# A first layer norm with x loaded whole and ahead of the weights, two tiles of statistics at once, and turned tiles copied by ScalarE

## The diff under test

The load of x is no longer by tiles through four buffers: `p0_x` holds all 16 tiles, and five loads (of 2, 2, 4, 4 and 4 tiles) fill it without waiting for anything. SyncE issues the first two, then the eight vectors and `maa_w1`, then the other three, then the ten small loads of the two later layers. GpSimd issues the small weights as before, but waits for the fourth load of x before it issues `w_k`, `w_r`, `w_v` and `w_g`. Statistics are made for a pair of tiles: one sum over 128x2048 elements, two squares, and one each of the 128x2 operations. VectorE normalizes a pair after it has summed the next one. A turned tile lies in one bank, and ScalarE copies it to `xn` in one operation, two pairs behind. The preparation of `maa_w1` on VectorE moves from ahead of the stage to behind its second pair.

Left out of the diff are the hunks in which a wait for 32 copies becomes one for 16.

```diff
--- before.py
+++ after.py
@@ -161,10 +161,10 @@
 
         self.maa_f = m.f(8 * 160)
         self.maa_fm = m.f(8 * 160)
-        self.p0_x = [m.f(C) for _ in range(4)]
-        self.p0_sq = [m.f(C) for _ in range(4)]
-        self.p0_stats = m.f(32)
-        self.p0_xnt = [m.b(C) for _ in range(2)]
+        self.p0_x = m.f(NTT * C)
+        self.p0_sq = m.b(C)
+        self.p0_stats = m.f(24)
+        self.p0_xnt = [m.b(C) for _ in range(4)]
         m.off = mark
@@ -292,9 +292,10 @@
         sy.dma_start(out=t, in_=m.d[nm]).then_inc(s("consts"), 16)
 
 
+def sync_layer_consts(e, m, s):
     for l, y in enumerate(m.lay):
         for nm, t in (("lng", y.lngv), ("lnb2", y.lnbv), ("b2", y.b2v), ("b1p", y.b1v), ("qks", y.qks)):
-            sy.dma_start(out=t, in_=m.d[nm][l]).then_inc(s("a_vec"), 16)
+            e.e.dma_start(out=t, in_=m.d[nm][l]).then_inc(s("a_vec"), 16)
 
 
 CONSTS = 8 * 16
@@ -327,67 +328,108 @@
 CONSTS_V = 6
 
 
-def stat0(m, tt, j):
-    o = (tt % 4) * 8 + j
-    return m.p0_stats[:, o:o + 1]
+NP = NTT // 2
+
+
+def stat0(m, j, what):
+
+    o = (j % 2) * 12 + 2 * what
+    return m.p0_stats[:, o:o + 2]
+
+
+P0_LOADS = ((0, 2), (2, 2), (4, 4), (8, 4), (12, 4))
+
+
+def sync_p0_load(e, m, s, i):
+
+    t0, n = P0_LOADS[i]
+    e.e.dma_start(out=m.p0_x[:, t0 * C:(t0 + n) * C].rearrange("p (g n) -> p g n", g=n),
+                  in_=m.d["x"][t0 * 128:(t0 + n) * 128, :].rearrange("(g p) n -> p g n", p=128)).then_inc(s(f"p0_x{i}"), 16)
+
+
+def wait_p0_loaded(e, s, j):
+    e.wait_ge(s(f"p0_x{j if j < 2 else 1 + j // 2}"), 16)
 
 
 def sync_p0(e, m, s):
-    for tt in range(NTT):
-        e.wait_ge(s("p0_norm"), tt - 3)
-        e.e.dma_start(out=m.p0_x[tt % 4], in_=m.d["x"][tt * 128:(tt + 1) * 128, :]).then_inc(s(f"p0_x{tt % 4}"), 16)
+    for j in range(2):
+        sync_p0_load(e, m, s, j)
+    sync_consts(e, m, s)
+    sync_p1_weights(e, m, s)
+    for j in range(2, len(P0_LOADS)):
+        sync_p0_load(e, m, s, j)
+    sync_layer_consts(e, m, s)
+
+
+def act_p0_turned(e, m, s, tt):
+    e.wait_ge(s("p0_tr"), tt + 1)
+    dst = m.xn.rearrange("p (c t) -> p c t", c=8)[:, :, 1 + tt * 128:1 + (tt + 1) * 128]
+    e.e.activation(dst, m.ps[tt % 4].bitcast(BF16).rearrange("p (c t) -> p c t", c=8), AF.Copy).then_inc(s("p0_xn"), 1)
 
 
 def act_p0(e, m, s):
     sc = e.e
-    for tt in range(NTT):
-        e.wait_ge(s(f"p0_x{tt % 4}"), 16 * (tt // 4 + 1))
-        e.wait_ge(s("p0_norm"), tt - 3)
-        sc.activation(m.p0_sq[tt % 4], m.p0_x[tt % 4], AF.Square, accum_out=stat0(m, tt, 0)).then_inc(s("p0_act"), 1)
-        e.wait_ge(s("consts_v"), CONSTS_V)
-        e.wait_ge(s("p0_dve"), 4 * tt + 4)
-        sc.activation(stat0(m, tt, 5), stat0(m, tt, 4), AF.Ln, bias=m.cc[LN_EPS]).then_inc(s("p0_act"), 1)
-        e.wait_ge(s("p0_act"), 3 * tt + 2)
-        sc.activation(stat0(m, tt, 6), stat0(m, tt, 5), AF.Exp, scale=-0.5).then_inc(s("p0_act"), 1)
+    e.wait_ge(s("consts_v"), CONSTS_V)
+    for j in range(NP + 2):
+        if j < NP:
+            wait_p0_loaded(e, s, j)
+            for g in range(2):
+                e.wait_ge(s("p0_act"), 4 * j + g if g else 4 * j - 2)
+                sc.activation(m.p0_sq, m.p0_x[:, (2 * j + g) * C:(2 * j + g + 1) * C], AF.Square,
+                              accum_out=stat0(m, j, 0)[:, g:g + 1]).then_inc(s("p0_act"), 1)
+        if j >= 2:
+            for g in range(2):
+                act_p0_turned(e, m, s, 2 * (j - 2) + g)
+        if j < NP:
+            e.wait_ge(s("p0_dve"), 4 * j + 4)
+            sc.activation(stat0(m, j, 4), stat0(m, j, 4), AF.Ln, bias=m.cc[LN_EPS]).then_inc(s("p0_act"), 1)
+            e.wait_ge(s("p0_act"), 4 * j + 3)
+            sc.activation(stat0(m, j, 5), stat0(m, j, 4), AF.Exp, scale=-0.5).then_inc(s("p0_act"), 1)
+
+
+def dve_p0_norm(e, m, s, tt):
+    j, g = divmod(tt, 2)
+    e.wait_ge(s("p0_act"), 4 * j + 4)
+    e.wait_ge(s("p0_tr"), tt - 3)
+    e.e.tensor_scalar(m.p0_xnt[tt % 4], m.p0_x[:, (2 * j + g) * C:(2 * j + g + 1) * C], stat0(m, j, 2)[:, g:g + 1],
+                      stat0(m, j, 5)[:, g:g + 1], ALU.subtract, ALU.mult).then_inc(s("p0_norm"), 1)
 
 
 def dve_p0(e, m, s):
+
     v = e.e
-    for tt in range(NTT):
-        xb = m.p0_x[tt % 4]
-        ssq, sx, mu, mu2, var, _, rstd = (stat0(m, tt, j) for j in range(7))
-        e.wait_ge(s(f"p0_x{tt % 4}"), 16 * (tt // 4 + 1))
-        v.tensor_reduce(sx, xb, AX.X, ALU.add).then_inc(s("p0_dve"), 1)
-        e.wait_ge(s("p0_dve"), 4 * tt + 1)
-        v.tensor_scalar_mul(mu, sx, 1.0 / C).then_inc(s("p0_dve"), 1)
-        e.wait_ge(s("p0_dve"), 4 * tt + 2)
-        v.tensor_tensor(mu2, mu, mu, ALU.mult).then_inc(s("p0_dve"), 1)
-        e.wait_ge(s("p0_dve"), 4 * tt + 3)
-        e.wait_ge(s("p0_act"), 3 * tt + 1)
-        v.scalar_tensor_tensor(var, ssq, 1.0 / C, mu2, ALU.mult, ALU.subtract).then_inc(s("p0_dve"), 1)
-        e.wait_ge(s("p0_act"), 3 * tt + 3)
-        e.wait_ge(s("p0_tr"), 2 * (tt - 1))
-        v.tensor_scalar(m.p0_xnt[tt % 2], xb, mu, rstd, ALU.subtract, ALU.mult).then_inc(s("p0_norm"), 1)
-        for g in range(2):
-            bank = m.ps[(tt * 2 + g) % 4].bitcast(BF16)
-            dst = m.xn.rearrange("p (c t) -> p c t", c=8)[:, g * 4:(g + 1) * 4, 1 + tt * 128:1 + (tt + 1) * 128]
-            e.wait_ge(s("p0_tr"), tt * 2 + g + 1)
-            v.tensor_copy(dst, bank[:, 0:512].rearrange("p (c t) -> p c t", c=4)).then_inc(s("p0_xn"), 1)
+    for j in range(NP + 1):
+        ssq, sx, mu, mu2, var, _ = (stat0(m, j, i) for i in range(6))
+        if j < NP:
+            wait_p0_loaded(e, s, j)
+            v.tensor_reduce(sx, m.p0_x[:, 2 * j * C:2 * (j + 1) * C].rearrange("p (g n) -> p g n", g=2), AX.X, ALU.add).then_inc(s("p0_dve"), 1)
+        if j >= 1:
+            dve_p0_norm(e, m, s, 2 * j - 2)
+        if j < NP:
+            e.wait_ge(s("p0_dve"), 4 * j + 1)
+            v.tensor_scalar_mul(mu, sx, 1.0 / C).then_inc(s("p0_dve"), 1)
+        if j >= 1:
+            dve_p0_norm(e, m, s, 2 * j - 1)
+        if j < NP:
+            e.wait_ge(s("p0_dve"), 4 * j + 2)
+            v.tensor_tensor(mu2, mu, mu, ALU.mult).then_inc(s("p0_dve"), 1)
+            e.wait_ge(s("p0_dve"), 4 * j + 3)
+            e.wait_ge(s("p0_act"), 4 * j + 2)
+            v.scalar_tensor_tensor(var, ssq, 1.0 / C, mu2, ALU.mult, ALU.subtract).then_inc(s("p0_dve"), 1)
+        if j == 1:
+            dve_p1_weights(e, m, s)
 
 
 def pe_p0(e, m, s):
     t = e.e
     e.wait_ge(s("identb"), 16)
     for tt in range(NTT):
+        bank = m.ps[tt % 4].bitcast(BF16)
         e.wait_ge(s("p0_norm"), tt + 1)
-        for g in range(2):
-            n = tt * 2 + g
-            bank = m.ps[n % 4].bitcast(BF16)
-            e.wait_ge(s("p0_xn"), n - 3)
-            for j in range(4):
-                ct = g * 4 + j
-                i = t.transpose(bank[:, j * 128:(j + 1) * 128], m.p0_xnt[tt % 2][:, ct * 128:(ct + 1) * 128], m.identb)
-            i.then_inc(s("p0_tr"), 1)
+        e.wait_ge(s("p0_xn"), tt - 3)
+        for ct in range(8):
+            i = t.transpose(bank[:, ct * 128:(ct + 1) * 128], m.p0_xnt[tt % 4][:, ct * 128:(ct + 1) * 128], m.identb)
+        i.then_inc(s("p0_tr"), 1)
@@ -446,6 +488,7 @@
     gp.dma_start(out=m.td_w2, in_=m.d["td_w2"]).then_inc(s("p1_small"), 16)
     gp.dma_start(out=m.maa_w2a, in_=m.d["maa_w2"][0:128, :]).then_inc(s("p1_small"), 16)
     gp.dma_start(out=m.maa_w2b, in_=m.d["maa_w2"][128:160, :]).then_inc(s("p1_small"), 16)
+    e.wait_ge(s("p0_x3"), 16)
     for nm in ("w_k", "w_r", "w_v", "w_g"):
         gp.dma_start(out=m.W[nm].rearrange("p (g n) -> p g n", g=8),
                      in_=m.d[nm].rearrange("(g p) n -> p g n", p=128)).then_inc(s("p1_" + nm), 16)
@@ -2052,7 +2095,6 @@
 
 def vector_program(e, m, s):
     dve_consts(e, m, s)
-    dve_p1_weights(e, m, s)
     dve_p0(e, m, s)
     dve_p1(e, m, s)
     dve_p2(e, m, s)
@@ -2093,8 +2135,6 @@
 
 
 def sync_program(e, m, s):
-    sync_consts(e, m, s)
-    sync_p1_weights(e, m, s)
     sync_p0(e, m, s)
     sync_p1(e, m, s)
     sync_p2(e, m, s)
```

More of the change, by code:

```diff
@@ L472, in dve_p1_zeros @@
     v = e.e
-    e.wait_ge(s("p0_xn"), 32)
+    e.wait_ge(s("p0_xn"), NTT)
     v.memset(m.keep, 1.0).then_inc(s("p1_keep"), 1)
```

## The computation

```python
def _layernorm(x, axis=-1, eps=1e-5):
    m = jnp.mean(x, axis=axis, keepdims=True)
    v = jnp.var(x, axis=axis, keepdims=True)
    return (x - m) / jnp.sqrt(v + eps)

xn = _layernorm(x)                        # the stage that changes
xx = shift(xn) - xn                       # one token back
t5 = tanh((xn + xx * tmx) @ maa_w1)       # 1024 -> 160
m = einsum('btfe,fec->fbtc', t5, maa_w2)  # five mixes
xw, xk, xv, xr, xg = (xn + xx * (t + m_i) for each of the five)
r, k, v = xr @ Wr, xk @ Wk, xv @ Wv
g = silu(xg @ Wg)
...                                       # recurrence, group norm, @ Wo -> s
x = x + s * silu(ffn(xn))                 # ffn: two layers of local attention and GEGLU
```

## Baseline

| what | us |
|---|---|
| time, median of 3 (lowest, highest) | 2505.72 (2503.94, 2531.3) |
| time of the profiled execution | 2506.43 |
| its span on the slowest core, core 4 | 2504.9 |
| spans of the 8 cores | 2497.7 to 2504.9 |
| mean granted TensorE clock, die 0 and die 1 | 0.909 and 0.908 |
| core 4: the first sum of a tile on VectorE follows the square at | 56.90 |
| core 4: the last two copies into `xn` begin, and are busy for | 142.04, 0.85 |
| core 4: the chain's first product with `w_k` and `w_r` (L738) | 184.18 |
| core 4: `w_k`, `w_r`, `w_v`, `w_g`, from issue to landing | 24.5, 39.0, 61.8, 76.1 |

### One profiled run, no edit

How to read it: one execution, slowest core, us unless ns; L and a number is a source line. 1 busy time by engine, 2 the same in 40 slices (tenths; PEclk the granted TensorE clock), 3 DMA queues, 4 the chain that set the end, 5 groups by cost and what they waited for, 6 DMA issues and landing times.

```text
span 2504.9 us, 31496 instructions; the slowest of 8 cores (2497.7 to 2504.9 us)
## 1 busy us (share of the span) xinstructions
PE 1933.7 (77%) x10067; PEld 877.0 (35%) x10240; DVE 1136.9 (45%) x1685; ACT 840.0 (34%) x1546; POOL 379.4 (15%) x398
## 2 busy tenths in 40 slices
PE   0159988962334788867899999978786799999998
PEld 0113333331222233322344444433332244444444
DVE  1568879854665433345222222344334522222355
ACT  0313323332332567753111100256775311120022
POOL 1001011023444000154100000000015410001000
PEclk9979999985555889988999999988998899999999
DMA  9401111155332000000322124300000032215344
GB/s 166 128 0 43 52 42 43 53 140 112 85 85 59 9 9 1 13 14 9 51 34 42 32 47 67 52 15 9 1 16 12 9 51 34 43 31 87 65 150 157
DMA packets 93487, 129.42 MB, mean 52 GB/s; under 512 B 42032, under 2 KB 59568, under 8 KB 93328
## 3 DMA queue, kind: packets, MB, share of 16 engines
q0 software_dynamic: 28928, 71.05, 16.3%
q1 hardware_dynamic: 64400, 56.35, 7.5%
HBM read 156.48 MB, written 29.36 MB: 74 GB/s over the span
## 4 chain that ended last, share of the span: by engine, by line
PE 64%; DVE 12%; issue 9%; ACT 6%; DMA 3%; POOL 2%; SPq 1%; DVEq 1%; ACTq 0%; POOLq 0%
PE ps L1770 22%; PE pw L1900 9%; PE pw L1221 4%; PE pw L738 4%; PE ps L1958 3%; PE pw L1283 2%; PE ps L1264 2%; PE pw L762 2%; PE pw L1982 2%; PE ps L1269 2%; DMA arena<-x 2%; PE ps L710 1%; DVE arena L497 1%; DMA arena<-v_d 1%; POOL arena L1745 1%
## 5 line engine op out<-in xcount | busy, mean ns | idle before, releaser
L1770 PE MATMUL ps<-arena 128*128 128x512 bf16 x2760 | 616.3, 382 | 36.5 <-DVE arena L1788 33.1
L1770 PEld LDWEIGHTS ps<-arena 128*128 128x128 bf16 x2816 | 275.2, 98 | 377.0 <-issue 48.0
L1788 DVE SCALAR_TENSOR_TENSOR arena<-ps,arena 128x512 bf16<-128x512 f32 x176 | 131.5, 749 | 464.6 <-ACT arena L1781 464.6
L1781 ACT ACTIVATE arena<-ps,arena 128x512 bf16<-128x512 f32 x176 | 120.9, 687 | 521.4 <-PE ps L1770 521.3
L1900 PE MATMUL pw<-arena 128*128 128x512 bf16 x1035 | 227.1, 379 | 1.1
L1409 ACT ACTIVATE arena<-ps,arena 128x512 bf16<-128x512 f32 (+1 forms) x448 | 204.4, 524 | 29.3 <-PE ps L1269 27.4
L1548 DVE TENSOR_TENSOR arena<-pw,arena 64x512 bf16<-64x512 f32 x64 | 44.1, 688 | 236.2 <-ACT arena L1424 236.2
L1900 PEld LDWEIGHTS pw<-arena 128*128 128x128 bf16 x1056 | 103.3, 98 | 124.6
L1757 POOL DMA_DIRECT2D arena<-w1p x44 | 23.5, 536 | 706.7 <-PE ps L1770 416.5
L762 PE MATMUL pw<-arena 128*128 128x512 bf16 x500 | 121.0, 388 | 8.3 <-ACT arena L674 5.4
L1221 PE MATMUL pw<-arena 128*128 128x512 bf16 x494 | 125.4, 397 | 2.6 <-DVE arena L1916 1.2
(11 more groups left out here) (181 smaller groups left out, 2751.1 us busy)
## 6 DMA issues: line engine op xcount, KB each, us to landing
arena<-w1p POOLq DMA_DIRECT2D x44, 512.0 KB, 5.1
arena<-w2p POOLq DMA_DIRECT2D x32, 352.0 KB, 5.7
arena<-x SPq DMA_DIRECT2D x16, 512.0 KB, 5.7
arena<-x POOLq DMA_DIRECT2D x16, 512.0 KB, 4.0
out<-arena SPq DMA_DIRECT2D x16, 512.0 KB, 2.8
arena<-wqkv POOLq DMA_DIRECT2D x2, 3072.0 KB, 25.6
kk_d<-arena SPq DMA_DIRECT2D x32, 128.0 KB, 1.8
rq_d<-arena SPq DMA_DIRECT2D x32, 128.0 KB, 1.8
```

The costliest lines, as they stand in the source:

```text
L1770: i = e.e.matmul(m.pb[2 * (n % 2) + a], y.w1[p % 4][:, k * 256 + a * 128:k * 256 + a * 128 + 128], m.xn_at(k, t * 512, 512), start=(k == 0 ...
L1781: e.e.activation(y.ggb[n % 2], m.pb[2 * (n % 2) + 1], AF.Gelu, bias=y.b1v[:, 2 * p + 1:2 * p + 2]).then_inc(s("g_gg"), 1)
L1788: e.e.scalar_tensor_tensor(y.h4[p][:, t * 512:(t + 1) * 512], m.pb[2 * (n % 2)], y.b1v[:, 2 * p:2 * p + 1], y.ggb[n % 2], ALU.add, ALU.mul ...
```

## Measured

The kernel now needs 3.3% less time.

The changed kernel takes 2428.3 us (median of 3, 2425.2 to 2432.1), beside 2505.7 us for the kernel before in the same comparison (2503.9 to 2531.3). The ratio is 0.9669 with a 95% interval of 0.959 to 0.9747, so it is 3.3% faster; the two medians by themselves differ by 77.4 us, or 3.1%, while the ratio also counts the 2531.3 us. Executions in the chip's slower state, in which one die or both run at a lower clock (here 2554.9 us after and 2713.2 us before), are left out of all times and ratios, though the trace of the new work with the old load order is of one of them (2714.4 us). The profiled execution of the changed kernel took 2428.3 us, with a span of 2426.7 us on core 1.

The account below looks back on a forecast made before the run. The first stage lies wholly on the path to the end: last load of x at 55 us, two pairs (11) and tail (5) end it at about 71, 72 us earlier. 2505.7 - 71 gives about 2435; predicted 2436 us, range 2424 to 2451.

Parts of the forecast that it names:

- forecast time: Whole kernel: 2505.7 us less the 72 us gained in the first stage, with 71 subtracted; predicted 2436 us.
- its sum for the stage's end: First stage: last load of x at 55 us, plus two pairs (11 us) and the tail (5 us), about 71 us.
- Everything gained in the first stage was said to reach the end: Rest of the kernel: moves forward unchanged, since the second stage waits for all of xn; 2505.7 - 71, about 2435 us.
- The first load was to land by 10 us: Start of first stage: x's first load, issued ahead of everything, lands by 10 us; nothing was normed until about 55.5 before.
- ScalarE was to set the pace, at 5.5 us a pair: First stage: two squares of 1.06, two copies of 1.1 each, functions and gaps 1.2; 8 pairs 44 us, against 86.
- x was to need 41 us at 205 GB/s, with the last load at 55 us: First-stage loads: 8.4 MB of x at the busiest stretch's rate, then small loads, last quarter sharing engines with the weights.
- The stage was to end at about 71 us, two pairs and a tail behind the last load: End of first stage: two pairs (11 us) and tail (5 us) after the load at 55 us; 72 us earlier.
- The late weights were to be there in time: After first stage: weights start some 40 us later; w_k and w_r needed near 113 us, 4.2 MB long there.
- The rival, that the weights would starve x as they had before: x's last load lands at 115 us, stage ends at 132, products wait 15 us or more; about 2510 us; no own chance.

## Afterwards

### Why the prediction was right

The main cause of the gain (3.3% by the ratio, 77.4 us by the medians) is that the first stage, which everything else waits for, ends 79.1 us earlier: at 61.7 us instead of 140.8, as the mean of the cores. Two things did it in about equal parts. With the new order of the loads alone (x whole and first, weights behind it) the stage ended at 99.5 us and the kernel took 2469.4 us. What the rest brings, from 99.5 to 61.7 us, is mostly the lag between a tile's statistics and its normalization and copy: with the lag alone added the stage ended at 71.6 us, and the pairs and ScalarE's copies together gave the last 9.9 us. The forecast time came out within 8 us, but its sum for the stage's end took the wrong wait as the last one, and two of its errors cancelled in part (below).

- **Everything gained in the first stage was said to reach the end.** Right. The stage became 79.1 us shorter and the mean span 80.4 us shorter. Five variants between the two kernels lie on the same line: their stages ended 25.5, 41.3, 51.3, 72.2 and 75.3 us earlier, and their ratios to the kernel before on the same chip (0.9888, 0.9842, 0.9803, 0.9714, 0.9705), taken of 2508.1 us, are 28, 40, 49, 72 and 74 us. The sixth, with the lag alone added to the new load order, ended its stage 69.2 us earlier; the mean span of its profiled execution is 67.9 us shorter, but its ratio (0.9791, 0.9744 to 0.9838) gives only 52 us, since one of its three times is 20 us above the others.
- **The first load was to land by 10 us.** Right: on core 1 the first sum began at 7.53 us, where it had begun at 51.58 us before.
- **ScalarE was to set the pace, at 5.5 us a pair.** The engine was right and the pace was 4.6: on core 1 its first squares of two pairs start at 46.76 and 51.34 us. The two copies took 1.81 us from start to next start and not 2.2, and two squares, with their reads of the sum, 2.28; the logarithm and the exponential took 0.49 and had no gaps around them, for which about 0.7 too much had been added. Over eight pairs that is 7 us, but the forecast time did not use eight pairs: the pace stood in it only for the last two, where it was about 2 us too large.
- **x was to need 41 us at 205 GB/s, with the last load at 55 us.** This was the term that was most off. On core 1 the five loads took 39 us from the first issue (1.1 us) to the last landing (40.1 us), all other loads of that time included, so the 14 us put on top of the 41 for the small loads and for sharing with the weights did not come. The 205 GB/s were not the highest (40 to 60 us before had 221), and they were the rate of a mixture: in that stretch of the kernel before, 60 to 80 us on core 4, x and the weights moved about 2 MB each, but the weights, converted from float32 to bf16 on the way and counted by the bytes that arrive, took 67% of the DMA engines' time and x 32%. In the changed kernel x almost alone moves 324 GB/s (20 to 35 us) and such weights alone 165, both with the engines fully busy.
- **The stage was to end at about 71 us, two pairs and a tail behind the last load.** It ended at 61.7 (64.1 on the slowest core), and this step had the wrong wait last. Once x had begun to arrive, the DMA held ScalarE up once, for 11.1 us ahead of the third load, and never behind it. On core 1 the path to the end is that third load at 28.2 us, six pairs at 4.6 us, and 4.7 us of tail, which is 60.5 us. The forecast's own path, with the loads as they came, would have given 40.1 + 9.2 + 5, or 54 us. Putting the last load 15 us too late and the pace 0.9 us too slow added 17 us, and leaving out the path from the third load took off 6; that the two went against each other, and the stage's end was only 10 us off, is luck.
- **The late weights were to be there in time.** Right. On core 1 `w_k` was issued at 35.3 us and landed 17.9 us later, at 53 us, and `w_r` at 66 us; the first product needed them at 103.5 us.
- **The rival, that the weights would starve x as they had before.** It is real, but the change closes it, since GpSimd issues the four long weights only when the fourth load of x has landed. With that one wait taken out, x still first in its own queue, the third load came at 48.4 us instead of 28.2, the stage ended at 89.5 us and the kernel took 2459.5 us. That is 28 us of stage for one line. Even so it stayed well below the time before: the rival's 132 us for the stage's end supposed that x's last load would take as long as the last weight had, 76 us, and land at 115; even without the wait it landed at 75.3 us.

What the parts are worth depends on their company. The new work with the old order of loads moved the stage's end by 25.5 us only (115.3 us, 2480.1 us), because the pairs waited for x; the new order with the old work moved it by 41.3 us, because each tile still took 5.4 us. The sum is 67 us and both together gave 79. Undone singly in the changed kernel, ScalarE's copies cost 6.9 us of stage (2437.7 us) and the pairs 3.8 us (2434.1 us), so two tiles at once, the most visible part of the new work, is its smallest.

One thing stays open in part: the third load of x, 2 MB issued at 8.8 us, took 19.3 us on core 1, while the one behind it landed 7 us after it. The trace shows what ran beside it. From 10 to 15 us the small weights on GpSimd's queue had a DMA share of 0.78 for 0.52 MB, and SyncE's whole queue moved 0.45 MB at 0.55, against 1.45 MB in the next 5 us (cores 0, 4 and 5 show 0.74 to 0.78; the times of packets overlap, so the shares of two queues can add up to more than 1). The loads of one queue also ran into each other: after the third had landed only 2.6 MB came over SyncE's queue until the last was there, so by this count at least 1.6 MB of the 4.2 MB of the last two were there before. What each is worth is not shown, since no kernel here moved the small weights or issued the later loads later; the 11.1 us that ScalarE waits for this load are the largest idle time left in the stage.

### What to carry to other kernels

When a first stage feeds everything, read two numbers for it from the trace: when its first input lands, and how much of its period the engine that sets the pace is busy; here 55.5 us and 3.3 of 5.4 us told of both halves of the gain. Put the input first and also hold back what other queues would send beside it, and let each engine start the next tile before it finishes the last one: a lag of one step for the normalization and two for the copy gave 28 us (2.7 of them from copying a whole bank at once), thinning the operations 4 to 10. A rate in GB/s carries over only to transfers of the same kind; here the rate of converting loads, counted by what arrives, was half that of plain ones.

### What the runs showed of the hardware

- The converting loads (float32 in DRAM, bf16 in SBUF) moved 165 to 171 GB/s counted by what arrived, plain float32 loads 324 GB/s, both with all DMA engines busy (shares 1.07 and 1.01 on core 1). Counted by what was read the two are alike: 2 x 165 = 330 GB/s.
- The two queues shared the engines. With the long weights issued at 4.7 us instead of 35.3, x's third load landed at 48.4 us instead of 28.2 although it stood first in its own queue.
- A copy of 128x1024 bf16 out of one PSUM bank took VectorE 0.68 us and ScalarE 1.01 us, while two copies of half that size took VectorE 2 x 0.42. The Trainium skill gives in "VectorE: DVE Perf Modes", section "The TRN2 errata — SBUF-src ops pay a fixed extra latency per instruction", a fixed part and a part by elements for such copies. An estimate from that table is 0.66 us for VectorE's copy (two elements a cycle) and 1.00 us for ScalarE's. The runs agree within 4% for these two. For the copy of half a bank the same table gives an estimate of 0.39 us, and the kernel before took 0.42 us, 8% more.
- The first stage is at a granted clock of 1.00, the upper level (2.4 GHz), throughout, although TensorE is busy for only 1.9, 3.7 and 9.3 us of its three stretches of 20 us. In the stretch from 80 to 100 us of the changed kernel (core 1), where the short matmuls of the mixes wait for VectorE, the mean was 0.59, so mostly the lower level (1.2 GHz), as it had been from 160 to 180 us before (core 4): this dip moved forward with the work and was neither cured nor made worse by the earlier start.
